# Attention one-hots: four comparisons with a scalar operand for one comparison of two tensors

### What is the reference?

```python
e = leaky_relu((s_src + p_src)[src] + (s_dst + p_dst)[dst], 0.2)   # per edge and head, 4 heads
ex = exp(e - segment_max(e, dst)[dst])
a = ex / segment_sum(ex, dst)[dst]
out = segment_sum(ft[src] * a[:, :, None], dst)                    # ft: 6250 x 4 x 64
```

### What does the change do?

Each comparison of a half (`[128, 4, 128]` against destinations spread over the nodes) becomes four comparisons of `[128, 128]`, each with one column of destinations as its per-partition scalar operand. The node numbers are read from `c.iota` in SBUF, where they were read from `nodes` in PSUM. The semaphore is raised by the last of the four.

```diff
                     for h in range(2):
-                        dve.tensor_tensor(oh[p][h][:, :, :], spread(nodes[:, :].unsqueeze(1), [P, HK, P]),
-                                          spread(dl[p][:, h * HK:(h + 1) * HK].unsqueeze(2), [P, HK, P]),
-                                          ALU.is_equal).then_inc(onehot_ready, 1)
+                        for k in range(HK):
+                            last = dve.tensor_scalar(oh[p][h][:, k, :], c.iota[:, :], dl[p][:, h * HK + k:h * HK + k + 1], None, ALU.is_equal)
+                        last.then_inc(onehot_ready, 1)
```

### Where does the old version spend its time?

The page is one execution under the profiler, slowest core; times in us unless marked ns, Lnnn a source line. Parts: engine busy times, 40 slices in busy tenths (PEclk is TensorE's granted clock), DMA queues, the critical chain, the costliest instruction groups (busy, mean ns, idle before and its releaser), DMA issues. The chain is left out here.

```text
span 5245.3 us, 89406 instructions
## 1 busy us (share of the span) xinstructions
PE 3922.4 (75%) x17956; PEld 2580.5 (49%) x17957; DVE 2228.3 (42%) x5797; ACT 1569.2 (30%) x4250; POOL 3476.9 (66%) x3602
## 2 busy tenths in 40 slices
PE   5566666777777777646996459999988897786877
PEld 3444455555555555434664325555554454453535
DVE  5555555666666666651224323332322332231222
ACT  1233344444445454432333301221111121110102
POOL 3577777777777777362222477777777777777774
PEclk9778888888899999857998779999999998897978
DMA  3344444443444443132324755555555555555554
GB/s 107 97 107 107 107 107 107 107 107 107 107 107 107 107 106 100 48 114 96 96 88 152 234 159 159 160 162 162 160 160 161 156 163 162 155 159 162 157 158 110
DMA packets 382052, 680.26 MB, mean 130 GB/s; under 512 B 166642, under 2 KB 234337, under 8 KB 381867
## 3 DMA queue, kind: packets, MB, share of 16 engines
q0 software_dynamic: 201792, 597.03, 40.9%
q1 hardware_dynamic: 144562, 49.93, 4.1%
q10 hardware_dynamic: 35641, 32.63, 2.0%
HBM read 616.15 MB, written 62.36 MB: 129 GB/s over the span
## 5 line engine op out<-in xcount | busy, mean ns | idle before, releaser
L2005 POOL DMA_INDIRECT sums_and_experts_rows<-rows_sums,sums_and_experts_idx x1760 | 1715.7, 975 | 602.3 <-issue 563.5
L809 POOL DMA_INDIRECT attend_bounded_rows<-rows_attention,attend_bounded_idx x1568 | 1483.0, 946 | 517.7 <-issue 465.8
L2055 PE MATMUL sums_and_experts_accp<-sums_and_experts_rows,sums_and_experts_oh 128*128 x1752 | 679.3, 426 | 389.2 <-SPq L2022 334.9
L912 PE MATMUL attend_bounded_accp<-attend_bounded_msg,attend_bounded_oh 128*128 128x260 f32 x1952 | 642.7, 486 | 284.2 <-DVE attend_bounded_msg L1026 283.9
L912 PEld LDWEIGHTS attend_bounded_accp<-attend_bounded_msg,attend_bounded_oh 128*128 128x128 f32 x1952 | 450.9, 242 | 463.3 <-issue 205.3
L912 PE MATMUL attend_bounded_accp<-ttend_bounded_msg_second,attend_bounded_oh 128*128 128x260 f32 x1952 | 609.3, 439 | 71.1 <-DVE ttend_bounded_msg_second L1026 71.0
L2195 ACT ACTIVATE sums_and_experts_hid<-sums_and_experts_up,all_aff 128x512 f32<-128x512 f32 (+1 forms) x416 | 311.4, 752 | 1066.7 <-PE sums_and_experts_up L2096 564.6
L2056 PE MATMUL sums_and_experts_accp<-sums_and_experts_rows,sums_and_experts_oh 128*128 x1752 | 526.9, 301 | 0.0
L2055 PEld LDWEIGHTS sums_and_experts_accp<-sums_and_experts_rows,sums_and_experts_oh 128*128 x1752 | 184.0, 105 | 684.2 <-issue 553.1
L912 PEld LDWEIGHTS attend_bounded_accp<-ttend_bounded_msg_second,attend_bounded_oh 128*128 128x128 f32 x1952 | 365.4, 208 | 132.9 <-DVE ttend_bounded_msg_second L1026 95.2
L2293 DVE TENSOR_TENSOR sums_and_experts_oh<-sums_and_experts_nodes,all_dst_all 128x512 f32 x438 | 303.5, 693 | 211.7 <-PE sums_and_experts_accp L2056 146.1
(11 more groups left out here) (300 smaller groups left out, 5076.6 us busy)
## 6 DMA issues: line engine op xcount, KB each, us to landing
sums_and_experts_rows<-rows_sums,sums_and_experts_idx POOLq DMA_INDIRECT x1760, 3.1
attend_bounded_rows<-rows_attention,attend_bounded_idx POOLq DMA_INDIRECT x1568
experts_gelu_rows<-slot_rows SPq DMA_DIRECT2D x28, 516.0 KB, 3.8
collect_y<-results POOLq DMA_DIRECT2D x14, 896.0 KB, 7.0
rows_sums<-collect_thirds SPq DMA_DIRECT2D x7, 1344.0 KB, 5.2
sums_and_experts_own<-turned_rows ACTq DMA_DIRECT2D x53, 128.0 KB, 2.9
rows_attention<-project_rows SPq DMA_DIRECT2D x7, 910.0 KB, 4.5
turned_rows<-collect_xt SPq DMA_DIRECT2D x7, 896.0 KB, 4.2
```

What stands on the lines that cost most here:

```text
L809: pool.indirect_dma_start(rows[:, u, k, :], None, tab, bass.IndirectOffsetOnAxis(ap=idx[u][:, k:k + 1], axis=0)).then_inc(gathered[u], 16)
L912: return pe.matmul(accp[p][:, 0:H * A], oh[p][h][:, k, :], msg[p][h][:, k, :, :].rearrange("p h a -> p (h a)"), start=(h == 0 and k == 0), ...
L2005: pool.indirect_dma_start(rows[k][:, u, :], None, tab, bass.IndirectOffsetOnAxis(ap=idx[:, u, k:k + 1], axis=0)).then_inc(gathered[u][k % ...
L2055: pe.matmul(acc[:, :], mine, rows[k][:, ds(slot, 1), 0:2 * D].rearrange("p a d -> p (a d)"), start=False, stop=False)
```

### What were the times without the change?

| what | value |
|---|---|
| median of 3 runs | 5243.22 us (5239.85 to 5244.68) |
| the profiled execution | 5246.98 us, span 5245.3 us |
| TensorE clock granted, mean share of full | 0.876 |
| busy share of the span | PE 75%, POOL 66%, VectorE 42%, ScalarE 30% |
| one-hots of the attention (L1003) | 488 instructions, 313.1 us busy, from 192.2 to 2173.2 us |
| gathers of the attention (L809) | 1568 instructions, 1483.0 us busy, from 181.6 to 2156.1 us |

### Did it help?

Change in run time: +0.82%.

| what | before | after |
|---|---|---|
| median of 4 runs | 5242.49 us (5239.85 to 5244.68) | 5285.65 us (5283.33 to 5287.85) |
| the profiled execution | 5246.98 us, span 5245.3 us | 5283.33 us, span 5281.6 us |
| one-hots of the attention | 313.1 us busy in 488 | 414.0 us busy in 1952 |

The changed kernel is slower by 43.2 us: a ratio of 1.0082, with a 95% interval of 1.0065 to 1.01. The last one-hot of the attention starts at 2215.1 us, where it had started at 2173.2 us, 41.9 us later: the loss lies in the attention loop. The rest of the two profiled executions, behind the start of the last pair's one-hots, differs by 4.8 us the other way (3072.7 us before, 3067.9 us after).

A forecast was written before the change was run, and what follows sets the result against it. Gathers were taken to set the attention loop's pace up to 1400 us, VectorE from there to 2190 us. To the 5242 us before it added 45 us for late pairs and 10 us for early ones: 5298 us, range 5245 to 5400 us.

The forecast's parts named there:

- Eight comparisons take 1.71 us, 0.43 us more: One-hots of each attention pair: eight comparisons overlapping by 82 ns each take 1.71 us, 0.43 us more than the old two.
- The pairs from 1400 us on show it in full: Attention loop from 1400 to 2190 us: VectorE is the limit, so 0.43 us more over 105 pairs adds 45 us.
- The sign of the place: Waits in the profile before: ScalarE 442.6 us for landed rows up to 1400 us; VectorE 1.3 and 2.9 us after.
- Another 10 us from early pairs that come to wait on VectorE: Attention loop before 1400 us, paced by gathers: some pairs will come to wait on VectorE, put at 10 us.
- the late term: Attention loop from 1400 to 2190 us: longer one-hots on VectorE add 45 us over 105 pairs.
- The worse reading: Attention loop: GpSimd stands still while comparisons stream from and to SBUF, near 70 us on top, 5368 us; chance one in four.
- The way to no loss: One-hots: fixed part hides almost wholly, about 140 ns per further comparison, eight take 1.27 us, time stays 5242 us.

### Why was the prediction right, and where it missed?

The main cause: each of the six more comparisons that a pair takes brings its own fixed time, which outweighs anything that the new form saves, and in the last 100 or so of 244 pairs VectorE sets the pace, so the time of the run grows by it. Eight comparisons of 128 columns keep VectorE busy for 1.70 us a pair where two of 512 took 1.28 us. Cutting the comparisons in four and changing nothing else cost 40.1 us, where the whole change cost 43.2 us. And of the 42.0 us by which the attention loop grew in the profiled executions, 35.1 us lie after the first 141 pairs.

- *Eight comparisons take 1.71 us, 0.43 us more.* Nearly so: 1.697 us and 0.414 us more, averaged over 244 pairs. The length of one was taken from a like instruction elsewhere in the kernel (286 ns; it came out at a median of 281), and the overlap of neighbours from the old comparisons (82 ns each; in an undisturbed row of eight the starts lie (1.65 - 0.281) / 7 = 0.196 us apart, so 85 ns).
- *The pairs from 1400 us on show it in full: 105 x 0.43 = 45 us.* Right in place and too large in size: 35.1 us. Late in the loop the typical time from one pair's one-hots to the next went from 7.38 to 7.76 us, 0.38 us more, and over 102 such steps that is 39 us. Before the change VectorE had still waited 3.5 us there for the factors and the one-hots' buffers; these waits are gone after it, and they took up the rest. The sign of the place was in the waits: up to 1400 us ScalarE had waited 442.6 us for landed rows, and from there on VectorE waited for the other engines hardly at all. With the new comparisons in the late 103 pairs alone the kernel lost 44.1 us, but that it comes out so near to the 45 is partly luck: about 7 us of it are idle time that the split of the loop in two brought with it.
- *Another 10 us from early pairs that come to wait on VectorE.* This is the step that failed, in its reason more than in its size: the first 141 pairs took 6.8 us longer, mostly by longer gathers. From 200 to 1400 us 957 gathers started instead of 961, at a mean of 951 ns instead of 946: 4 x 1.25 us, 5 us. Some 2 us are left for pairs that waited on VectorE. With the new form in those 141 pairs alone the kernel lost 8.9 us, again by longer gathers (954 ns), and VectorE kept slack: it still waited 79.6 us for the factors. The forecast's total was 12 us over the measured one; in the profiled executions the late term was 10 us too large and this one 3 us.
- *The worse reading: GpSimd stands still while a comparison streams, 70 us on top.* GpSimd and VectorE do hold each other up, but by less than a tenth of that: from 200 to 1400 us the 288 gathers of the changed kernel that ran beside a comparison took 964 ns on average and the other 668 took 945, so 288 x 19 ns, 5.5 us. The Trainium skill, SBUF — State Buffer, section "SBUF: two separate sides", says that a VectorE instruction which takes two SBUF ports, and GpSimd, lock each other out. The trace agrees that both sides lose: besides the longer gathers, the slowest comparison from SBUF took 530 ns, where from PSUM it was 352 ns at most. But the gathers' mean rose by 5 ns of 946 over the loop.
- *The way to no loss: the fixed part hides almost wholly and comparisons start 140 ns apart.* They start 196 ns apart.

What the forecast did not separate is what the fixed part is made of. Three kernels differ in one thing each; each cost is against the kernel before as measured beside it. Cutting the comparisons in four, with two tensors and PSUM kept, cost 40.1 us. Passing the destinations as a scalar operand as well brought that to 100.0 us. Reading the node numbers from SBUF instead brought it back to 43.2 us. The scalar operand's price and the faster source nearly cancel, and what is left is the number of instructions.

### What carries over to other kernels?

Price a split by the distance from start to start of the small instructions, and take it from like instructions of the same trace: at 128 columns the faster source gained 62 ns a comparison, just what the scalar operand cost. Ask in which stretch the engine's time is the end's time: 0.4 us a pair cost 6.8 us over the first 141 pairs and 35.1 us over the rest, though every pair runs the same code. An experiment that splits a loop needs its own idle time taken off: here the second loop brought 6.8 us that no comparison caused.

### What did the runs show of the hardware?

- A comparison with a scalar per partition took 343 ns on 128 columns from PSUM, where one of two tensors on the same source and columns took 281 ns: 62 ns more for the form alone.
- The same scalar-operand comparison took 281 ns from SBUF: 62 ns less than from PSUM over 128 columns. One width does not tell a rate from a fixed part. The Trainium skill, VectorE: DVE Perf Modes, section "Mode 2×_2P — use both read ports for one tensor", has instructions with one tensor source run at two results a cycle from SBUF and not from PSUM; this trace agrees in direction, with 62 ns between the two.
- Neighbouring comparisons overlap. With two tensors eight of 128 columns took 1.67 us, so the starts are (1.67 - 0.281) / 7 = 0.198 us apart, and two of 512 took 1.28 us, 0.60 us apart. From the one to the other are 384 columns and 0.40 us, so about 1.04 ns a column, and 0.198 us less 128 x 1.04 ns leaves some 65 ns that each further comparison pays and cannot hide.
- GpSimd and a comparison that reads and writes SBUF hold each other up only in part of a gather. Of the changed kernel's gathers from 200 to 2200 us, the 335 that began while a comparison ran took 972 ns on average, the other 1217 took 945 ns; with the node numbers in PSUM it was 948 ns either way. The other way round, the 554 comparisons that started in the first 400 ns of a gather took 279 ns on average, and none over 300. Of the 609 that started 400 to 800 ns into one, 349 took over 300 ns, and each of these ended 44 to 122 ns behind the end of the gather.
